# LoRA residual in split fp32: ScalarE's bank copies ahead of its casts, edge matmuls ahead of main ones in two pairs, weight sums in another order

## The chip, the core and the metric

One core of a Trainium2 chip runs the whole problem. The metric is the device time of one execution in microseconds; beside it stands one profiled execution, whose rows are read below. TensorE multiplies into eight PSUM banks, VectorE (DVE), ScalarE (ACT) and GpSimd (POOL) work on SBUF, and SyncE (SP) issues nearly all DMAs. Each engine runs its own instructions strictly in the order in which they are written, and waits on semaphores where the code says so.

## The reference

```python
result = jnp.einsum('bsd,od->bso', x, base_weight) + base_bias     # x: 128 x 64 x 1024
A, Bw = lora_A_w[adapter_ids], lora_B_w[adapter_ids]               # 32 adapters of rank 16
h = jnp.einsum('bsd,brd->bsr', x, A)
result = result + jnp.einsum('bsr,bor->bso', h, Bw)
return x + result
```

All of it is fp32 with 1024 columns in and out. The identity of the residual is added to the weight, so that x times (W + 1) is one product.

## The kernel before

**Tiles and pairs.** Two sequences of 64 rows make a tile of 128 rows, two tiles (t = 0, 1) a pair, and there are 32 pairs. Every fp32 factor is split into a high part, cast to the matmul's fp32r type by ScalarE (`xh`, `wh`), and a low remainder made by VectorE (`xl`, `wl1`, `wl2`). The weight's 1024 columns are a left half (main bank of 288 columns and edge bank with the other 224 and the columns of A) and a right half (bank right).

**Two kinds of pairs.** Pairs 0 and 1 run `plain`: every product of high and low parts on its own. From pair 2 on, `one_pair` runs in a loop, two pairs to a body, the last two written out behind it. It saves products with sums of the weight's parts (t1 to t4, made once, ahead of the loop) and of x's parts (s1 to s4, made for every pair). On TensorE such a pair is: product 1 (xh of tile 0 by wl1 into bank prod[0]), product 6 (s2 by t2 into prod[1]), product 7 (s3 by t3 into prod[0]), product 5 (s1 by t1 into prod[1]), the low matmuls of main and edge, the high ones of right, main and edge, and among these the transposition of h (L573, `turn_h`) and the products with B (`lora`). The names of the code's semaphores follow these numbers: p1_done, p6_done, p7_done, p5_done.

**How the banks are emptied in the loop.** ScalarE copies product 1 out of prod[0] (L551) and reports p1_kept; product 7 waits for that, since it starts prod[0] anew. VectorE adds product 6 to that copy (u2, L905), then product 7 (u3, L912), then product 5 twice (u4, L918, and L922). Product 5 waits for u2.

**What else stands in the engines' order for pair p.** ScalarE: the cast of the next pair's x, tile 0 (`high_x`, L461), the copy L551, the cast of tile 1, the casts of the next B (`high_b`, L477), then h and the next A. VectorE: the transposes of the next x (L708), u2, the transposes of the next B (L758), u3, the transposes of the next A, u4, L922, the sums s1 and s2 (L726, L732), the low halves of the next x (`low_x`, L717) and of the next B (`low_b`, L767), then `split_h` (L773 to L779), which makes what `turn_h` transposes, and the additions of the main, edge and right banks into the result. POOL: s3 (L433) and s4 (L442) of the next pair. SP: `read_b` of pair p, the loads of x of pair p + 2, `write_b` of pair p + 1 (L264, waits for `low_b`), the loads of A (L244) and B (L254) of pair p + 2 with their addresses read from SBUF, and the stores.

**Ahead of the loop.** `low_x` of a pair waits for `xl_used`, which TensorE reports after the last matmul that reads the old low half. In `plain`, main and edge matmuls alternate in one group of low ones and one of high ones; `h_done` follows the high group. After pair 0 ScalarE empties its banks by `keep_left` and `keep_second` (L490 to L499) and scales t1 (L532). `chunks` are the two halves of a weight sum. The loop on TensorE waits for all of t1 to t4.

Of the kernel before, what the change touches and what calls it, by code (L numbers as in the profile page):

```python
# [6 lines left out]
Q = 32  # L7
NQ = 4
KT = 8
R = 16  # L10
SPT = 2
HALF = 512
MAIN = 288
EDGE = HALF - MAIN
A2_AT = 0
H1_AT = 2 * Q
# [3 lines left out]
TINY = 2.0 ** -12  # L20
# [9 lines left out]
def lora_residual(nc, x, ids, weight, bias, lora_a, lora_b, out):  # L30
# [29 lines left out]
    with ExitStack() as ctx:  # L60
# [395 lines left out]
        def _(act):  # L456
# [6 lines left out]
            def high_a(p, t, first=False):  # L463
                act.wait_ge(a_is_turned, 2 * p + t + 1)
                if not first:
                    act.wait_ge(h_done[t], p)
                nc.scalar.copy(wh[:, :, AH_AT[t]], a_turned[:, t]).then_inc(ah_ready[t], 1)
# [11 lines left out]
            def keep_h_low(p, t):  # L479
                act.wait_ge(h_done[t], p + 1)  # L480
                nc.scalar.copy(h_low[:, t, :], edge[t][:, LOW_AT[t]]).then_inc(h_low_kept, 1)  # L481
# [38 lines left out]
            high_x(1, 1, 1, False)  # L520
            keep_h_low(0, 0)
            keep_h_low(0, 1)
            high_a(1, 0)
            high_a(1, 1)
            high_b(1, 0)
            high_b(1, 1)
            keep_left(0, 0)
            keep_second(0, 0)
            for c in range(2):
                act.wait_ge(t1_apart, c + 1)  # L530
                part = t1[:, KT // 2 * c:KT // 2 * (c + 1)]
                nc.scalar.mul(part, part.bitcast(F32), 1.0 / TINY).then_inc(t1_ready, 1)  # L532
            high_x(2, 0, 0)
            high_x(2, 0, 1)
            keep_h_low(1, 0)
            keep_h_low(1, 1)
            high_a(2, 0)
            high_a(2, 1)
            act.wait_ge(w_ready_pool, len(POOL_PANELS))
            high_a_again(2)  # L540
            high_b(2, 0)
            high_b(2, 1)
            keep_left(1, 1)
            keep_second(1, 1)

            def one_pair(p, b, i, one_more, two_more):
                if one_more:
                    high_x(p + 1, 1 - b, 0)
                act.wait_ge(p1_done, p - PLAIN + 1)
                act.wait_ge(stored[0][b], 16 * i)  # L550
                nc.scalar.copy(res[:, b, 0, 0:HALF], prod[0][:, :]).then_inc(p1_kept, 1)  # L551
                if one_more:
                    high_x(p + 1, 1 - b, 1)
                    high_b(p + 1, 0)
                    high_b(p + 1, 1)
                keep_h_low(p, 0)
                if one_more:
                    high_a(p + 1, 0)
                keep_h_low(p, 1)
                if one_more:  # L560
                    high_a(p + 1, 1)
                    high_a_again(p + 1)
# [4 lines left out]
        def _(pe):  # L567
# [15 lines left out]
                left = multiply(edge[t][:, EDGE_AT[t]], h_stat[0:rows, t], b_moving[0:rows, t, EDGE_COLS[t]], last=True)  # L583
                return left, multiply(right[t][:, :], h_stat[0:rows, t], b_moving[0:rows, t, RIGHT], last=True)

            def low_by_left(t, table, at, k):

                lo = at - H1_AT
                multiply(main[t][:, 0:MAIN], xl[:, t, k, :],
                         table[:, k, at + MAIN_COLS[t].start:at + MAIN_COLS[t].stop], first=k == 0)  # L590
                start = at + MAIN if t == 0 else at - Q
                return multiply(edge[t][:, EDGE_HIGH[t]], xl[:, t, k, :], table[:, k, start:start + EDGE + Q], first=k == 0)

            def high_by_left(b, t, k):

                multiply(main[t][:, 0:MAIN], xh[:, b, t, k, :],
                         wh[:, k, H1_AT + MAIN_COLS[t].start:H1_AT + MAIN_COLS[t].stop])
                start = H1_AT + MAIN if t == 0 else A2_AT
                return multiply(edge[t][:, 0:EDGE + 2 * Q], xh[:, b, t, k, :], wh[:, k, start:start + EDGE + 2 * Q])

            def plain(p, b):

                widths = [HALF // 2] * 2 if p == 0 else [HALF]
                at = 0
                for g, width in enumerate(widths):
                    for t in range(2):
                        if p == 0:
                            pe.wait_ge(w_ready, 2 * (g + 1))
                        if g == 0:
                            pe.wait_ge(xl_ready, 2 * p + t + 1)  # L610
                            if p > 0:
                                pe.wait_ge((first_ready, second_ready)[t], p)
                        bank = right[t][:, at:at + width]
                        high = slice(H2_AT + at, H2_AT + at + width)
                        for k in range(KT):
                            multiply(bank, xh[:, b, t, k, :], wh[:, k, high], first=g == 0 and k == 0)
                            mm = multiply(bank, xh[:, b, t, k, :], wl2[:, k, at:at + width])
                            multiply(bank, xl[:, t, k, :], wh[:, k, high])
                        if g == len(widths) - 1:
                            mm.then_inc(wl2_used, 1)  # L620
                    at += width
                if p == 0:
                    pe.wait_ge(w_ready, NW - len(POOL_PANELS))
                    pe.wait_ge(w_ready_pool, len(POOL_PANELS))
                for t in range(2):
                    pe.wait_ge(a_ready, 2 * p + t + 1)
                    if p > 0:
                        pe.wait_ge((left_kept, second_ready)[t], p)
                    for k in range(KT):
                        mm = low_by_left(t, wh, H1_AT, k)  # L630
                    mm.then_inc(xl_used[t], 1)
                    for k in range(KT):
                        multiply(edge[t][:, EDGE_AT[t]], xh[:, b, t, k, :], wl1[:, k, EDGE_COLS[t]])
                    if t == 1:
                        if p == 0:
                            pe.wait_ge(ident_ready, NQ + 1)
                        turn_h(p, 0)
                    for k in range(KT):
                        mm = high_by_left(b, t, k)
                        if t == 1 and k == 3:  # L640
                            left, whole = lora(p, 0)
                            left.then_inc(left_done, 1)
                            whole.then_inc(right_done, 1)
                    mm.then_inc(h_done[t], 1)
                    for k in range(KT):
                        multiply(main[t][:, 0:MAIN], xh[:, b, t, k, :], wl1[:, k, MAIN_COLS[t]])
                        if t == 1 and k == 4:
                            turn_h(p, 1)
                lora(p, 1)[1].then_inc(second_done, 1)

            def product(bank, stationary, moving):
# [11 lines left out]
            def one_pair(p, b, i, one_more, two_more):  # L663
# [10 lines left out]
                for t in range(2):  # L674
                    pe.wait_ge(xl_ready, 2 * p + t + 1)
                    pe.wait_ge(a_ready, 2 * p + t + 1)
                    if t == 1:
                        pe.wait_ge(ah_by_t4, seven)
                    pe.wait_ge((left_kept, second_ready)[t], p)
                    for k in range(KT):  # L680
                        mm = low_by_left(t, wh if t == 0 else t4, H1_AT if t == 0 else Q, k)
                    mm.then_inc(xl_used[t], 1)
                pe.wait_ge(first_ready, p)
                for t in range(2):
                    for k in range(KT):
                        multiply(right[t][:, :], xh[:, b, t, k, :], wh[:, k, H2_AT:H2_AT + HALF], first=k == 0)
                        mm = high_by_left(b, t, k)
                        if t == 1 and k == 4:
                            turn_h(p, 0)
                    mm.then_inc(h_done[t], 1)  # L690
# [12 lines left out]
        def _(dve):  # L703
# [166 lines left out]
            turn_x(2, 0)  # L870
            turn_x(2, 1)
            sums(2, 0, False)
            low_x(2, 0, 0)
            split_h(1, 0)
            keep_own(1, 0)
            dve.wait_ge(t2_ready, 2)
            for c in range(2):
                nc.vector.tensor_tensor(t4[:, chunks[c], Q:Q + HALF], wh[:, chunks[c], left_half].bitcast(F32),
                                        t2[:, chunks[c]].bitcast(F32), ALU.subtract).then_inc(t4_ready, 1)
            split_h(1, 1)  # L880
            dve.wait_ge(wl2_used, 4)
            nc.vector.scalar_tensor_tensor(t3[:, chunks[0]], wh[:, chunks[0], right_half].bitcast(F32), TINY,
                                           wl2[:, chunks[0]].bitcast(F32), ALU.mult, ALU.subtract).then_inc(t3_ready, 1)
            keep_own(1, 1)
            nc.vector.scalar_tensor_tensor(t3[:, chunks[1]], wh[:, chunks[1], right_half].bitcast(F32), TINY,  # L885
                                           wl2[:, chunks[1]].bitcast(F32), ALU.mult, ALU.subtract).then_inc(t3_ready, 1)
            low_x(2, 0, 1)
            turn_a(2, 0)
            low_a(2, 0)
# [79 lines left out]
```

## Time and profile before

| | us |
|---|---|
| median of 3 runs | 809.61 (807.72 to 810.72) |
| the profiled execution | 808.4 |
| its span, from the first to the last instruction | 806.7 |

| engine | busy us | share of the span |
|---|---|---|
| TensorE, matmuls | 739.9 | 92% |
| VectorE | 585.0 | 73% |
| GpSimd | 168.0 | 21% |
| ScalarE | 165.1 | 20% |

The span has two parts. Until about 127 us the weight is loaded, split and summed, and the pairs 0, 1 and 2 run with long waits of TensorE. From there on the same 23 us repeat for every pair. TensorE is nearly always busy in that part, but busy time of pipelined matmuls overlaps, so the table doesn't say how much of a pair is waiting: that is read from the starts of single groups.

### The profile page before, as it was taken

Reading aid. Unit: us, or ns where it says so; the run is one execution under the profiler, and the core shown is the slowest. Engines: PE = TensorE matmul, PEld = TensorE weight load, DVE = VectorE, ACT = ScalarE, POOL = GpSimd, SP = SyncE. Lnnn points to the kernel's source line nnn. Section 1 sums busy time; section 2 is a strip of 40 time slices with the busy share of each in tenths; the row PEclk is TensorE's granted clock in tenths of the full one; section 3 lists DMA queues with packets and bytes.
Section 4 is the critical chain, followed back from the end, with each engine's and each line's share of the span. In section 5 each row is a group of like instructions: output and inputs, shape, how many; then the busy total and the mean of one; then the engine's idle time right before and its main releaser. Section 6 shows DMA issues by size and latency. Waiting matters only on the chain. (4 is left out here: it accounts for less than half of the span.)

```text
span 806.7 us, 14538 instructions
## 1 busy us (share of the span) xinstructions
PE 739.9 (92%) x4192; PEld 649.1 (80%) x4192; DVE 585.0 (73%) x1151; ACT 165.1 (20%) x343; POOL 168.0 (21%) x114
## 2 busy tenths in 40 slices
PE   1769788999999999999999999999999999999997
PEld 1768677888888888888888888888888888888886
DVE  4966857777778777777887777778777777787752
ACT  2414122211212222112122211212222112122200
POOL 4602012212122221211222212122221121222210
PEclk9888798999999999999999999999999999999999
DMA  9635355556666555566665556666555566665541
GB/s 202 139 112 168 72 160 165 161 144 183 187 192 176 158 158 153 152 189 189 189 162 161 157 143 173 188 189 190 151 160 156 142 185 189 189 170 160 160 132 56
DMA packets 123347, 130.28 MB, mean 162 GB/s; under 512 B 12738, under 2 KB 106947, under 8 KB 123332
## 3 DMA queue, kind: packets, MB, share of 16 engines
q1 hardware_dynamic: 122756, 129.57, 57.8%
q10 hardware_dynamic: 576, 0.52, 0.3%
q8 instruction: 7, 0.11, 0.1%
q14 instruction: 8, 0.07, 0.0%
HBM read 79.70 MB, written 50.33 MB: 161 GB/s over the span
## 5 line engine op out<-in xcount | busy, mean ns | idle before, releaser
L569 PE MATMUL right<-wh,xh 128*128 128x512 f32 (+1 forms) x528 | 210.2, 398 | 23.1 <-DVE t L804 16.5
L569 PE MATMUL prod<-t,s 128*128 128x512 f32 x720 | 178.5, 398 | 22.2 <-ACT res L551 22.2
L569 PEld LDWEIGHTS prod<-t,s 128*128 128x128 f32 x720 | 135.1, 191 | 61.0 <-issue 33.6
L442 POOL TENSOR_TENSOR s<-xl,s 128x1024 fp32r<-128x1024 f32 x30 | 72.2, 2406 | 413.8 <-PE right L569 411.3
L569 PE MATMUL main<-wh,xh 128*128 128x288 f32 x512 | 151.4, 297 | 0.0
L569 PE MATMUL edge<-wh,xh 128*128 128x288 f32 x512 | 150.2, 295 | 0.0
L569 PEld LDWEIGHTS right<-wh,xh 128*128 128x128 f32 x528 | 101.6, 192 | 24.4 <-DVE t L804 16.5
L569 PEld LDWEIGHTS edge<-wh,xh 128*128 128x128 f32 x512 | 96.9, 189 | 21.3
L433 POOL TENSOR_TENSOR s<-xh 128x1024 fp32r<-128x1024 f32 x30 | 73.2, 2438 | 186.7 <-PE prod L569 150.2
L461 ACT CAST xh<-x_turned 128x1024 fp32r<-128x1024 f32 x64 | 67.4, 1054 | 148.4 <-DVE x_turned L708 148.2
L569 PEld LDWEIGHTS main<-wh,xh 128*128 128x128 f32 x512 | 97.1, 190 | 0.0
L481 ACT COPY h_low<-edge 128x32 f32<-128x32 f32 x64 | 11.8, 185 | 409.4 <-PE edge L569 409.4
L708 DVE STREAM_TRANSPOSE x_turned<-x_raw 128x1024 f32<-128x1024 f32 x64 | 75.6, 1218 | 7.9 <-DMA x_raw<-in_x 7.9
L569 PE MATMUL main<-wh,xl 128*128 128x288 f32 x272 | 70.4, 297 | 5.8 <-DVE wh L750 5.8
L717 DVE TENSOR_TENSOR xl<-x_turned,xh 128x1024 fp32r<-128x1024 f32 x64 | 75.5, 1217 | 0.1
L773 DVE TENSOR_TENSOR h_sum<-edge,h_low 128x32 f32<-128x32 f32 x64 | 12.2, 191 | 83.5 <-ACT h_low L481 83.5
L569 PE MATMUL edge<-wh,xl 128*128 128x256 f32 x272 | 69.6, 284 | 0.0
L569 PE MATMUL right<-wh,s 128*128 128x512 f32 x240 | 64.4, 407 | 0.0
L569 PE MATMUL prod<-wl,xh 128*128 128x512 f32 x240 | 61.5, 399 | 1.4 <-DVE t L885 1.4
L785 DVE TENSOR_TENSOR h_stat<-prod,own 96x128 fp32r<-96x128 f32 x64 | 18.4, 287 | 59.9 <-PE prod L573 59.7
L569 PE MATMUL main<-t,xl 128*128 128x288 f32 x240 | 61.2, 295 | 0.0
L569 PE MATMUL edge<-t,xl 128*128 128x256 f32 x240 | 60.9, 281 | 0.0
(82 smaller groups left out, 1055.3 us busy)
## 6 DMA issues: line engine op xcount, KB each, us to landing
x_raw<-in_x SPq DMA_DIRECT2D x256, 128.0 KB, 3.4
out<-res SPq DMA_DIRECT2D x64, 512.0 KB, 2.9
b_moving<-b_bounce SPq DMA_DIRECT2D x192, 128.0 KB, 3.3
b_bounce<-b_split SPq DMA_DIRECT2D x64, 256.0 KB, 2.5
a_raw<-in_L_cond_lora_A_w SPq DMA_DIRECT2D x128, 64.0 KB
b_raw<-in_L_cond_lora_B_w SPq DMA_DIRECT2D x128, 64.0 KB, 1.8
w_raw<-in_L_cond_base_weight SPq DMA_DIRECT2D x12, 256.0 KB, 10.8
w_raw<-in_L_cond_base_weight ACTq DMA_DIRECT2D x4, 128.0 KB, 5.2
```

The costliest lines, as they stand in the source:

```text
L433: nc.gpsimd.tensor_tensor(s3[:, :, :], xh[:, b, 0].bitcast(F32), xh[:, b, 1].bitcast(F32), ALU.subtract).then_inc(s3_ready, 1)
L442: nc.gpsimd.tensor_tensor(s4[:, :, :], xl[:, 0].bitcast(F32), s2[:, :, :].bitcast(F32), ALU.subtract).then_inc(s4_ready, 1)
L461: nc.scalar.copy(xh[:, b, t], x_turned[:, t]).then_inc(xh_ready, 1)
L481: nc.scalar.copy(h_low[:, t, :], edge[t][:, LOW_AT[t]]).then_inc(h_low_kept, 1)
L569: return nc.tensor.matmul(bank, stationary, moving, start=first, stop=last, skip_group_check=True)
L708: nc.vector.transpose(x_turned[:, t].rearrange("p j (k c) -> p k j c", c=Q), x_raw[:, t].rearrange("p k (j c) -> p k j c", c=Q),).then_inc ...
L717: nc.vector.tensor_tensor(xl[:, t], x_turned[:, t], xh[:, b, t].bitcast(F32), ALU.subtract).then_inc(xl_ready, 1)
L773: nc.vector.tensor_tensor(h_sum[:, t, :], edge[t][:, HIGH_AT[t]], h_low[:, t, :], ALU.add).then_inc(h_summed, 1)
L785: nc.vector.tensor_tensor(h_stat[0:3 * Q, t], prod[t][0:3 * Q, 0:P], own[0:3 * Q, :], ALU.mult).then_inc(h_stat_ready, 1)
```

## The change

Nothing is added or removed; three things are put in another order. (1) On ScalarE the copy of product 1 out of its bank stands ahead of both casts of the next x, and ahead of the loop `keep_left` and `keep_second` stand ahead of the casts of A and B; the casts of A and B of pair 1 now come behind the scaling of t1. (2) In `plain` the matmuls of the edge bank (low, `wl1`, high) all precede those of the main bank. `h_done` follows the last high edge matmul, `xl_used` the last low main one. (3) On VectorE, for pair 2, both halves of t3 come ahead of `split_h(1, 0)`, the two halves of t4 are apart, and `low_x(2, 0, 0)` comes behind `split_h(1, 1)`.

```diff
@@ scalar @@
             keep_h_low(0, 0)
             keep_h_low(0, 1)
-            high_a(1, 0)
-            high_a(1, 1)
-            high_b(1, 0)
-            high_b(1, 1)
             keep_left(0, 0)
             keep_second(0, 0)
             for c in range(2):
                 act.wait_ge(t1_apart, c + 1)
                 part = t1[:, KT // 2 * c:KT // 2 * (c + 1)]
                 nc.scalar.mul(part, part.bitcast(F32), 1.0 / TINY).then_inc(t1_ready, 1)
+            high_a(1, 0)
+            high_a(1, 1)
+            high_b(1, 0)
+            high_b(1, 1)
...
             keep_h_low(1, 1)
+            keep_left(1, 1)
+            keep_second(1, 1)
             high_a(2, 0)
...
             high_b(2, 1)
-            keep_left(1, 1)
-            keep_second(1, 1)
 
             def one_pair(p, b, i, one_more, two_more):
-                if one_more:
-                    high_x(p + 1, 1 - b, 0)
                 act.wait_ge(p1_done, p - PLAIN + 1)
...
@@ tensor, plain @@
-                        mm = low_by_left(t, wh, H1_AT, k)
-                    mm.then_inc(xl_used[t], 1)
-                    for k in range(KT):
-                        multiply(edge[t][:, EDGE_AT[t]], xh[:, b, t, k, :], wl1[:, k, EDGE_COLS[t]])
+                        edge_low(t, wh, H1_AT, k)
...
                     for k in range(KT):
-                        mm = high_by_left(b, t, k)
-                        if t == 1 and k == 3:
-                            left, whole = lora(p, 0)
-                            left.then_inc(left_done, 1)
-                            whole.then_inc(right_done, 1)
+                        multiply(edge[t][:, EDGE_AT[t]], xh[:, b, t, k, :], wl1[:, k, EDGE_COLS[t]])
+                    for k in range(KT):
+                        mm = edge_high(b, t, k)
                     mm.then_inc(h_done[t], 1)
                     for k in range(KT):
+                        mm = main_low(t, wh, H1_AT, k)
+                    mm.then_inc(xl_used[t], 1)
+                    if t == 1:
+                        left, whole = lora(p, 0)
+                        left.then_inc(left_done, 1)
+                        whole.then_inc(right_done, 1)
+                    for k in range(KT):
+                        main_high(b, t, k)
+                    if t == 1:
+                        turn_h(p, 1)
+                    for k in range(KT):
                         multiply(main[t][:, 0:MAIN], xh[:, b, t, k, :], wl1[:, k, MAIN_COLS[t]])
-                        if t == 1 and k == 4:
-                            turn_h(p, 1)
@@ vector @@
             sums(2, 0, False)
+            dve.wait_ge(wl2_used, 4)
+            for c in range(2):
+                nc.vector.scalar_tensor_tensor(t3[:, chunks[c]], wh[:, chunks[c], right_half].bitcast(F32), TINY,
+                                               wl2[:, chunks[c]].bitcast(F32), ALU.mult, ALU.subtract).then_inc(t3_ready, 1)
+            split_h(1, 0)
...
```

In the loop's TensorE code `low_by_left` and `high_by_left` are only split into their main and edge matmuls, called one after the other as before.

ScalarE at the start of the loop's body (`res<-prod` is the copy of product 1, `xh<-x_turned` a cast of the next x). Before:

```order
L461 CAST xh<-x_turned 128x1024
L549 REGISTER_ALU
L550 REGISTER_ALU
L551 COPY res<-prod 128x512
L458 REGISTER_ALU
L461 CAST xh<-x_turned 128x1024
```

After:

```order
L548 REGISTER_ALU
L549 COPY res<-prod 128x512
L458 ISA
L461 CAST xh<-x_turned 128x1024
L458 REGISTER_ALU
L461 CAST xh<-x_turned 128x1024
```

The copy has moved from between the two casts to ahead of both.

ScalarE between pair 0's h and pair 2's x (`t<-t` is the scaling of t1, `wh<-a_turned` and `b_split` the casts of A and B of pair 1). Before:

```order
L467 CAST wh<-a_turned 128x8x32 x2
L477 CAST b_split<-b_turned 128x256 x2
L490 COPY res<-main 128x288
L491 COPY res<-edge 128x224
L493 COPY res<-right 128x512
L497 COPY res<-main 128x288
L498 COPY res<-edge 128x224
L499 COPY res<-right 128x512
L532 ACTIVATE t<-t 128x2048 x2
L461 CAST xh<-x_turned 128x1024 x2
```

After:

```order
L490 COPY res<-main 128x288
L491 COPY res<-edge 128x224
L493 COPY res<-right 128x512
L497 COPY res<-main 128x288
L498 COPY res<-edge 128x224
L499 COPY res<-right 128x512
L528 ACTIVATE t<-t 128x2048 x2
L467 CAST wh<-a_turned 128x8x32 x2
L477 CAST b_split<-b_turned 128x256 x2
L461 CAST xh<-x_turned 128x1024 x2
```

The four casts of A and B have moved behind the six copies and the two scalings.

VectorE around the h of pair 1 (L732/L738 makes s2; `h_sum` to `h_split` is split_h, `h_stat` keep_own; the SCALAR_TENSOR_TENSOR `t<-wh,t` are halves of t3, the TENSOR_TENSOR ones halves of t4). Before:

```order
L732 SCALAR_TENSOR_TENSOR s<-xh,s 128x1024
L717 TENSOR_TENSOR xl<-x_turned,xh 128x1024
L773 TENSOR_TENSOR h_sum<-edge,h_low 128x32
L776 CAST h_split<-h_sum 128x32
L777 CAST h_split<-h_sum 128x32
L779 TENSOR_TENSOR h_split<-h_sum,h_split 128x32
L785 TENSOR_TENSOR h_stat<-prod,own 96x128
L878 TENSOR_TENSOR t<-wh,t 128x4x512 x2
L773 TENSOR_TENSOR h_sum<-edge,h_low 128x32
```

After:

```order
L738 SCALAR_TENSOR_TENSOR s<-xh,s 128x1024
L881 SCALAR_TENSOR_TENSOR t<-wh,t 128x2048 x2
L779 TENSOR_TENSOR h_sum<-edge,h_low 128x32
L782 CAST h_split<-h_sum 128x32
L783 CAST h_split<-h_sum 128x32
L785 TENSOR_TENSOR h_split<-h_sum,h_split 128x32
L885 TENSOR_TENSOR t<-wh,t 128x4x512
L791 TENSOR_TENSOR h_stat<-prod,own 96x128
L779 TENSOR_TENSOR h_sum<-edge,h_low 128x32
```

t3 has moved ahead of the first split_h, the first low_x of pair 2 behind the second, and half of t4 with it.

## Rows read from the trace of the kernel before

**Rows 1.** Waits: engine, line, waited for; us in total, times, longest.
```profile
PE prod L569 <- ACT res L551: 22.2, 29, 1.8
```
**Rows 2.** Timeline, TensorE, one pair: start, us, engine, line, operation, tile, count [idle before].
```profile
454.61 1.98 PE L569 MATMUL prod<-wl,xh 128*128 128x512 f32 x8
456.43 1.98 PE L569 MATMUL prod<-t,s 128*128 128x512 f32 x8
459.14 3.89 PE L569 MATMUL prod<-t,s 128*128 128x512 f32 x16 [0.74 <-ACT res L551]
```
**Rows 3.** Timeline, ScalarE, the same pair.
```profile
457.47 1.05 ACT L461 CAST xh<-x_turned 128x1024 fp32r<-128x1024 f32 x1 [4.79 <-DVE x_turned L708]
458.42 0.58 ACT L551 COPY res<-prod 128x512 f32<-128x512 f32 x1
```
**Rows 4.** Timeline, VectorE, the same pair.
```profile
456.20 2.36 DVE L708 STREAM_TRANSPOSE x_turned<-x_raw 128x1024 f32<-128x1024 f32 x2
...
460.59 0.67 DVE L758 STREAM_TRANSPOSE b_turned<-b_raw 128x256 f32<-128x256 f32 x1 [0.21 <-DMA b_raw<-in_L_cond_lora_B_w]
...
463.07 0.69 DVE L918 TENSOR_TENSOR res<-prod,res 128x512 f32<-128x512 f32 x1 [0.33 <-PE prod L569]
```
**Rows 5.** Timeline, TensorE, the first transposition of h in pairs 30 and 31.
```profile
775.09 0.27 PE L573 MATMUL prod<-ident,h_split 128*96 128x128 f32 x1
...
797.30 0.27 PE L573 MATMUL prod<-ident,h_split 128*96 128x128 f32 x1
```
**Rows 6.** Timeline, SP's queue: six of the thirty writes of B from 99 us on.
```profile
99.43 0.85 SPq L264 DMA_DIRECT2D b_bounce<-b_split  x2
...
121.72 0.83 SPq L264 DMA_DIRECT2D b_bounce<-b_split  x2
...
144.65 0.82 SPq L264 DMA_DIRECT2D b_bounce<-b_split  x2
...
446.42 0.83 SPq L264 DMA_DIRECT2D b_bounce<-b_split  x2
...
469.64 0.83 SPq L264 DMA_DIRECT2D b_bounce<-b_split  x2
...
771.43 0.81 SPq L264 DMA_DIRECT2D b_bounce<-b_split  x2
```
**Rows 7.** Timeline, VectorE, the second transpose of B in pairs 2 and 3.
```profile
113.27 0.70 DVE L758 STREAM_TRANSPOSE b_turned<-b_raw 128x256 f32<-128x256 f32 x1 [1.47 <-DMA b_raw<-in_L_cond_lora_B_w]
...
136.22 0.68 DVE L758 STREAM_TRANSPOSE b_turned<-b_raw 128x256 f32<-128x256 f32 x1 [0.93 <-DMA b_raw<-in_L_cond_lora_B_w]
```
**Rows 8.** Timeline, TensorE, the two longest waits between pair 0 and pair 3.
```profile
61.96 0.77 PE L569 MATMUL right<-wh,xh 128*128 128x512 f32 x1 [6.64 <-ACT res L493]
...
122.65 0.45 PE L573 MATMUL prod<-ident,h_split 128*96 128x128 f32 x1 [3.67 <-DVE h_split L779]
```
**Rows 9.** Timeline, ScalarE, ahead of the loop.
```profile
57.17 0.41 ACT L467 CAST wh<-a_turned 128x256 fp32r<-128x256 f32 x1 [5.79 <-DVE a_turned L745]
...
62.70 3.76 ACT L532 ACTIVATE t<-t 128x2048 fp32r<-128x2048 f32 x2
```
**Rows 10.** Timeline, VectorE, ahead of the loop.
```profile
64.70 4.49 DVE L868 TENSOR_TENSOR t<-wh,t 128x2048 fp32r<-128x2048 f32 x2 [3.45 <-ACT t L532]
...
73.84 3.31 DVE L732 SCALAR_TENSOR_TENSOR s<-xh,s 128x1024 fp32r<-128x1024 f32 x1
...
94.05 1.22 DVE L717 TENSOR_TENSOR xl<-x_turned,xh 128x1024 fp32r<-128x1024 f32 x1
```
**Rows 11.** Windows: length; busy us of PE, PEld, DVE, ACT, POOL; granted clock; DMA.
```profile
119.00:127.00 8.00, 4.35 (x15) 3.88 (x16) 5.00 (x16) 0.79 (x3) 0.00 (x0) 0.62 0.81 196
```
**Rows 12.** Timeline, POOL, the sums s3 and s4 of pair 2.
```profile
72.63 3.44 POOL L433 TENSOR_TENSOR s<-xh 128x1024 fp32r<-128x1024 f32 x1 [36.50 <-ACT xh L461]
78.53 2.40 POOL L442 TENSOR_TENSOR s<-xl,s 128x1024 fp32r<-128x1024 f32 x1 [2.45 <-DVE xl L717]
```
**Rows 13.** Line L254, SP: the loads of B, from issue to landing.
```profile
DMA to landing us min/median/max: 1.6/1.8/2.7
```

More of the change, by code:

```diff
@@ L552, in one_pair @@
                 if one_more:
+                    high_x(p + 1, 1 - b, 0)
                     high_x(p + 1, 1 - b, 1)
@@ L584, in lora, with main_low, edge_low, main_high @@
                 return left, multiply(right[t][:, :], h_stat[0:rows, t], b_moving[0:rows, t, RIGHT], last=True)
[L586 to L590, printed above, removed]
+            def main_low(t, table, at, k):
+                return multiply(main[t][:, 0:MAIN], xl[:, t, k, :],
+                                table[:, k, at + MAIN_COLS[t].start:at + MAIN_COLS[t].stop], first=k == 0)
+            def edge_low(t, table, at, k):
                 start = at + MAIN if t == 0 else at - Q
                 return multiply(edge[t][:, EDGE_HIGH[t]], xl[:, t, k, :], table[:, k, start:start + EDGE + Q], first=k == 0)
-            def high_by_left(b, t, k):
-                multiply(main[t][:, 0:MAIN], xh[:, b, t, k, :],
-                         wh[:, k, H1_AT + MAIN_COLS[t].start:H1_AT + MAIN_COLS[t].stop])
+            def main_high(b, t, k):
+                return multiply(main[t][:, 0:MAIN], xh[:, b, t, k, :],
+                                wh[:, k, H1_AT + MAIN_COLS[t].start:H1_AT + MAIN_COLS[t].stop])
+            def edge_high(b, t, k):
                 start = H1_AT + MAIN if t == 0 else A2_AT
@@ L680, in one_pair @@
                     for k in range(KT):
-                        mm = low_by_left(t, wh if t == 0 else t4, H1_AT if t == 0 else Q, k)
+                        main_low(t, wh if t == 0 else t4, H1_AT if t == 0 else Q, k)
+                        mm = edge_low(t, wh if t == 0 else t4, H1_AT if t == 0 else Q, k)
                     mm.then_inc(xl_used[t], 1)
@@ L686, in one_pair @@
                         multiply(right[t][:, :], xh[:, b, t, k, :], wh[:, k, H2_AT:H2_AT + HALF], first=k == 0)
-                        mm = high_by_left(b, t, k)
+                        main_high(b, t, k)
+                        mm = edge_high(b, t, k)
                         if t == 1 and k == 4:
@@ L872, in _ @@
             sums(2, 0, False)
-            low_x(2, 0, 0)
[L874 to L883, printed above, removed]
+            dve.wait_ge(wl2_used, 4)
[3 more added lines that the diff above has]
+            split_h(1, 0)
+            dve.wait_ge(t2_ready, 2)
+            nc.vector.tensor_tensor(t4[:, chunks[0], Q:Q + HALF], wh[:, chunks[0], left_half].bitcast(F32),
+                                    t2[:, chunks[0]].bitcast(F32), ALU.subtract).then_inc(t4_ready, 1)
+            keep_own(1, 0)
+            split_h(1, 1)
+            low_x(2, 0, 0)
             keep_own(1, 1)
-            nc.vector.scalar_tensor_tensor(t3[:, chunks[1]], wh[:, chunks[1], right_half].bitcast(F32), TINY,
-                                           wl2[:, chunks[1]].bitcast(F32), ALU.mult, ALU.subtract).then_inc(t3_ready, 1)
+            nc.vector.tensor_tensor(t4[:, chunks[1], Q:Q + HALF], wh[:, chunks[1], left_half].bitcast(F32),
+                                    t2[:, chunks[1]].bitcast(F32), ALU.subtract).then_inc(t4_ready, 1)
             low_x(2, 0, 1)
```

## The prediction

> **What bounds the kernel now.** I read the waits first, then one pair of the loop engine by engine, then the SP queue, then the 120 us ahead of the loop. The waits show one repeated stall of TensorE: 22.2 us in 29 parts behind ScalarE's copy L551 [rows 1]. In the pair that begins at 454.61 the reader is to see that product 6 starts at 456.43 and product 7 only at 459.14, after a wait of 0.74 us [rows 2]. Product 7 overwrites bank prod[0], which L551 empties. That bank was full when product 1 ended, about 2.0 us into the pair, but ScalarE first casts the next x (L461): the cast waits for VectorE's transpose, begun at 456.20 [rows 4], starts at 457.47, and the copy follows at 458.42 [rows 3]. The copy is not slow, it stands behind a cast that nobody needs yet.
>
> What a pair costs without that stall can be read off too. The last pair has no next x, so no cast stands ahead of its copy: from the first transposition of h in pair 30 to that in pair 31 it takes 797.30 − 775.09 = 22.21 us [rows 5]. In the middle of the loop a pair takes 469.64 − 446.42 = 23.22 us [rows 6]. So the stall costs TensorE 1.01 us a pair, more than its 0.74 us of idle time, because the matmul pipeline has to fill again.
>
> **A second loop runs beside TensorE.** SP writes the split B of the next pair (L264), then issues the loads of A and B of the pair after it (L244, L254). VectorE transposes that B (L758); in its program order the additions u3 and u4, the sums, the two low halves of x and the low half of B (L767) stand behind this transpose, and L767 releases the next L264. That is a closed ring, one turn per pair. Its SP half is 446.42 to 460.59 = 14.17 us; VectorE waited 0.21 us for the DMA there, so it is the DMA's own time [rows 4, 6]. Its VectorE half is 113.27 to 121.72 = 8.45 and 136.22 to 144.65 = 8.43 us in two pairs in which no wait for TensorE lies inside it [rows 6, 7]. From 460.59 to 469.64 it is 9.05 us, with a wait of 0.33 us for product 5 in it [rows 4, 6]; I put the rest down to u3, which needs product 7. So the ring takes 14.17 + 8.43 = 22.60 us by itself. Today's 23.22 us hide it, TensorE's 22.21 would not.
>
> **The change, part by part.** *The copy ahead of the cast, in the loop.* The cast now waits for product 1 (2.0 us into the pair) and a copy of 0.58 us; its input is ready at about 2.8 us (456.20 and half of the two transposes' 2.36 us), so the first cast starts where it did and the second sooner. Nothing behind them on ScalarE moves back. prod[0] is free at about 2.7 us and product 6 ends at 3.65 us: product 7 no longer waits. What is late next: u2 needs both x transposes, which end 3.95 us into the pair, and passes over as much as L551, some 0.7 us. Product 5 starts 5.45 us into the pair, so 0.8 us are to spare. Then comes the transposition of h, behind L767 in VectorE's order. Today it follows L264 by 775.09 − 771.43 = 3.66 us; it can follow by 0.93 us, as at 121.72 and 122.65 [rows 5, 6, 8]. TensorE gains 0.39 us a pair on the ring, has used up these 2.7 us after some seven pairs, and then waits there.
>
> So the ring sets the loop. From the L264 at 99.43 to that at 771.43 it takes 672.0 us and 29 turns now. After: 22.29 and 22.93 us for the first two turns, which TensorE did not hold up [rows 6], then 27 × 22.60 = 610.2; sum 655.4. With the 3.66 us at the end shrinking to 0.93: 672.0 − 655.4 + 2.73 = 19.3 us gained. TensorE alone would have gained 28 × 1.01 = 28.3.
>
> *The work ahead of the loop.* What counts there is when the ring starts, so the L264 at 99.43, which waits for VectorE; TensorE's stalls matter little, since it waits 3.67 us for VectorE at 122.65 in any case [rows 8]. In pair 0 the low main matmuls come later, with them xl_used, for which VectorE's low_x(1) waits with split_h behind it; the edge matmuls bring h sooner, and pair 0 ends about where it did, at 61.96 − 6.64 = 55.3. ScalarE then empties the banks at once, the 6.64 us stall goes [rows 8], and pair 1 starts near 55. ScalarE's two multiplications of t1 (3.76 us [rows 9]) follow its copies, from about 56.0 to 59.7. But the casts of A of pair 1 now stand behind them and start at 59.7 instead of 57.17 [rows 9], 2.5 us later, and VectorE's low_a, turn_b and low_b queue behind those. Today VectorE is done with them 3.45 us ahead of 64.70, at 61.25, and waits for the multiplications [rows 10]; now it is done at 63.8 and starts t2 there: 0.9 us gained. t2, the transposes and the sums are as before, so s2 (73.84 + 3.31 [rows 10]) ends at 76.2. Now both halves of t3 stand ahead of split_h: at 2.2 us a half (4.49 for two of t2 [rows 10]) to 80.6, split_h to 81.4. TensorE is there from about 73 and waits some 8 us, a new stall in place of the old one. The sixteen matmuls behind it pass over as many columns as product 1, 1.8 us, and twice that at the lower clock, which the stage after the wait of 3.67 us shows for most of its time (0.62 granted [rows 11]): the second h is ready near 85.4, split_h and low_x end at 87.6. That low_x releases POOL's fourth sum, 2.40 us [rows 12], to about 90.1, and t4's second half is due at about 89.1, in the middle of it.
>
> POOL and VectorE hold each other up in such places: a sum of POOL took 3.44 us against the other's 2.40, and s2, begun inside it, ended 1.1 us after it [rows 10, 12]. So I let t4's second half start at 90.1 and low_x(2) at 92.3 instead of 94.05 [rows 10]: 1.75 us gained. Without the hold-up it is 2.8 us, with TensorE at its upper clock some 3.4 us; as the lower bound I take 0, if as much again slides elsewhere. (The Trainium skill, "SBUF — State Buffer", § Who interferes with whom, says that a VectorE instruction with two SBUF inputs and a GpSimd instruction that reads SBUF contend, the second one blocking until the first is done. By that rule the gain here is 1.75, by free sharing 2.8; the rows agree with the rule.)
>
> Sum against the profiled execution, 808.4 us with a span of 806.7: 19.3 + 1.75 = 21.1 us gained, 787.3. The median of the runs shown, 809.6, is 1.2 us above the profiled execution, so 788.5.
>
> **The rivals.** *TensorE sets the loop.* The ring might be shorter than I think: its first turn took 22.29 us [rows 6], nearly TensorE's 22.21. Against it: that turn ran ahead of the loop's body, with fixed addresses on SP. Gain 28.3 + 1.75 = 30.0, time 779.6. (The Trainium skill, "Perfetto Trace Analysis", § Optimization Strategy, asks to find the gaps on the engine to be optimized and make what blocks it start sooner; if closing the gap is all there is to it, this rival's time follows. The trace bears that out for the last pair alone.)
>
> *The ring is longer.* Its second turn took 22.93 us, with an SP half of 136.22 − 121.72 = 14.50 [rows 6, 7]. Against it: that was the body's first pass, and the turn in mid-loop has 14.17. Then 27 × 0.33 = 8.9 us are lost again: 797.4.
>
> *Slower than before.* With the ring tight, SP's spare time ahead of L264 goes and its DMAs stand closer together. The loads of B land in 1.8 us, at most in 2.7 [rows 13]. If all of them landed in 2.7, the ring would take 23.5 us: 27 × 0.9 = 24.3 us lost against 21.1 gained, 812; it decides from a landing of 2.6 us, and at 2.8 the time is over 814. Against it: no more bytes move, and the neighbours on the queue are the same.
>
> *The stall only moves.* If product 5 came to wait for u2 by what product 7 no longer waits, the loop would keep its 23.2 us: 809.6 − 1.75 = 808. Against it: the 0.8 us to spare, and the last pair, which shows nothing of the kind.
>
> **How the numbers follow.** Forecast, a ring of 22.6 us: 0.62 (785 to 793, from 0.1 us a turn and 0 to 3.4 us ahead of the loop). TensorE sets the loop 0.15, longer ring 0.14, stall only moves 0.05, slower 0.04. The likeliest gives 788.5. The range takes in the longer ring and reaches past the first rival's 779.6, 778.5 to 797.5; some 0.15 is left out, with what spreads around these times. A measurement of this kernel can tell 0.5% (4 us) from no change: faster 0.91, same 0.05, slower 0.04.
>
> **What would show it.** Right: no wait of TensorE for ScalarE's copy in the loop; instead waits of about 0.4 us a pair at the first transposition of h, for h_split, from about pair 9 on; VectorE waiting some 3 us a pair for the DMA of B; L264 rows 22.6 us apart; the L264 of 99.43 near 97.7; one stall of TensorE of some 8 us that ends near 81 and one of some 7 us that ends near 121. Wrong: L264 rows 22.2 apart and no wait at h (first rival), 22.9 apart (second), a landing of 2.6 us (third), product 5 waiting for u2 (fourth). The prediction fails most easily on the ring's 22.60 us: each 0.1 us of it is 2.7 us of the result.

## The result, and the profile after

The changed kernel takes 788.01 us, the median of 4 runs (787.01 to 789.31), against 809.7 us (807.72 to 810.72) for the kernel before in the same session: a ratio of 0.9736, 95% interval 0.9712 to 0.976, 21.7 us gained. I had forecast 788.5. The sum came out within half a microsecond, but two of its terms did not: they missed in opposite directions.

The profiled execution of the changed kernel took 789.31 us (span 787.6), the slowest of its four. The gain between the two profiled executions is therefore 19.1 us, and the traces can account for that much only. Parts 1 and 4 of the page (busy time; the chain that ended last, by engine and by line):

```profile
PE 733.2 (93%) x4192; PEld 646.6 (82%) x4192; DVE 576.8 (73%) x1151; ACT 171.8 (22%) x343; POOL 167.8 (21%) x114
...
SPq 39%; DVE 27%; issue 17%; DMA 8%; PE 6%; DVEq 1%; ACT 1%; POOL 0%; ACTq 0%; POOLq 0%
SPq L227 19%; SPq L244 11%; DVE xl L723 9%; DMA b_raw<-in_L_cond_lora_B_w 7%; SPq L254 5%; DVE s L732 5%; DVE a_turned L751 3%; SPq L264 3%; DVE res L918 2%; DVE res L924 2%; PE edge L568 2%; PE main L568 2%; DMA w_raw<-in_L_cond_base_weight 2%; DVE b_split L773 1%; PE right L568 1%
```

The reader is to see the contradiction: TensorE is busy 93% of the span and has 6% of the chain. The chain runs over SP's queue, the load of B and VectorE, so over the ring. Its largest line, L227, is SP reading from SBUF which adapters to load: 19% of the span, near 5 us of each turn, more than the issuing of the loads of A (L244). No run here shortens these reads. Line numbers have moved by a few: `turn_h` is L572, the copy L549, the transpose of B L764, `low_b` L773, `low_x` L723, `split_h` ends in L785.

The waits of TensorE and of VectorE that matter (columns as in [rows 1]):

```profile
PE prod L572 <- DVE h_split L785: 22.7, 26, 8.3
...
DVE b_turned L764 <- DMA b_raw<-in_L_cond_lora_B_w: 107.3, 58, 8.5
```

TensorE no longer waits for ScalarE's copy at all; the 22.2 us of [rows 1] are gone. In their place stand 26 waits at the transposition of h. Three of them, 0.44, 8.28 and 7.49 us, lie in pairs 0 to 2, so the 23 waits from pair 3 on share 22.7 − 16.2 = 6.5 us, 0.28 each on the mean. VectorE waits 107.3 us for loads of B.

SP's queue, the ring's starts at its beginning, in mid-loop and at its end:

```profile
96.20 0.84 SPq L264 DMA_DIRECT2D b_bounce<-b_split  x2
118.63 0.82 SPq L264 DMA_DIRECT2D b_bounce<-b_split  x2
...
128.57 4.22 SPq L254 DMA_DIRECT2D b_raw<-in_L_cond_lora_B_w  x4
142.86 0.83 SPq L264 DMA_DIRECT2D b_bounce<-b_split  x2
...
437.55 0.83 SPq L264 DMA_DIRECT2D b_bounce<-b_split  x2
...
447.25 3.03 SPq L254 DMA_DIRECT2D b_raw<-in_L_cond_lora_B_w  x4
...
460.15 0.82 SPq L264 DMA_DIRECT2D b_bounce<-b_split  x2
...
482.81 0.83 SPq L264 DMA_DIRECT2D b_bounce<-b_split  x2
...
755.04 0.81 SPq L264 DMA_DIRECT2D b_bounce<-b_split  x2
```

VectorE in the turn that begins at 437.55, the two transposes of B:

```profile
449.70 0.67 DVE L764 STREAM_TRANSPOSE b_turned<-b_raw 128x256 f32<-128x256 f32 x1 [2.11 <-DMA b_raw<-in_L_cond_lora_B_w]
451.71 0.67 DVE L764 STREAM_TRANSPOSE b_turned<-b_raw 128x256 f32<-128x256 f32 x1 [1.34 <-DMA b_raw<-in_L_cond_lora_B_w]
```

TensorE, the first transposition of h in pairs 1, 2 and 3, in mid-loop and in pair 30:

```profile
80.09 0.45 PE L572 MATMUL prod<-ident,h_split 128*96 128x128 f32 x1 [8.28 <-DVE h_split L785]
...
119.56 0.45 PE L572 MATMUL prod<-ident,h_split 128*96 128x128 f32 x1 [7.49 <-DVE h_split L785]
...
143.79 0.32 PE L572 MATMUL prod<-ident,h_split 128*96 128x128 f32 x1 [0.51 <-DVE h_split L785]
...
438.48 0.31 PE L572 MATMUL prod<-ident,h_split 128*96 128x128 f32 x1 [0.31 <-DVE h_split L785]
...
755.98 0.32 PE L572 MATMUL prod<-ident,h_split 128*96 128x128 f32 x1 [0.24 <-DVE h_split L785]
```

This is the ring closed. One turn is 460.15 − 437.55 = 22.60 us, of which SP and its DMAs have 451.71 − 437.55 = 14.16 and VectorE 8.44; the next is 22.66. The mean of the last 27 turns is (755.04 − 142.86) / 27 = 22.67. The transposition of h follows the write of B by 0.93 us in mid-loop and 0.94 at the end, where it followed by 3.66 at [rows 5, 6]. All the room that TensorE had is used up.

### The profile page after: what moved, and what is told of

It is laid out like the page before. It is cut to its first block, busy times and chain, and to the rows that moved or that the text cites. A ratio compares the mean times of both kernels' runs of the same rounds, so it can differ in the third digit from the quotient of the medians.

```text
span 787.6 us, 14538 instructions
## 1 busy us (share of the span) xinstructions
PE 733.2 (93%) x4192; PEld 646.6 (82%) x4192; DVE 576.8 (73%) x1151; ACT 171.8 (22%) x343; POOL 167.8 (21%) x114
## 4 chain that ended last, share of the span: by engine, by line
SPq 39%; DVE 27%; issue 17%; DMA 8%; PE 6%; DVEq 1%; ACT 1%; POOL 0%; ACTq 0%; POOLq 0%
SPq L227 19%; SPq L244 11%; DVE xl L723 9%; DMA b_raw<-in_L_cond_lora_B_w 7%; SPq L254 5%; DVE s L732 5%; DVE a_turned L751 3%; SPq L264 3%; DVE res L918 2%; DVE res L924 2%; PE edge L568 2%; PE main L568 2%; DMA w_raw<-in_L_cond_base_weight 2%; DVE b_split L773 1%; PE right L568 1%
## 5 line engine op out<-in xcount | busy, mean ns | idle before, releaser
L568 PE MATMUL prod<-t,s 128*128 128x512 f32 x720 | 169.1, 390 | 0.7 <-DVE res L911 0.7
L568 PE MATMUL edge<-wh,xh 128*128 128x288 f32 x512 | 147.7, 298 | 0.0
L568 PE MATMUL main<-wh,xh 128*128 128x288 f32 x512 | 147.0, 296 | 0.0
L764 DVE STREAM_TRANSPOSE b_turned<-b_raw 128x256 f32<-128x256 f32 x64 | 42.7, 675 | 107.3 <-DMA b_raw<-in_L_cond_lora_B_w 107.3
L568 PEld LDWEIGHTS main<-wh,xh 128*128 128x128 f32 x512 | 95.3, 189 | 0.1
L723 DVE TENSOR_TENSOR xl<-x_turned,xh 128x1024 fp32r<-128x1024 f32 x64 | 75.5, 1217 | 3.5 <-PE main L568 3.5
L568 PE MATMUL edge<-wh,xl 128*128 128x256 f32 x272 | 65.6, 285 | 5.8 <-DVE wh L756 5.8
L568 PE MATMUL main<-wh,xl 128*128 128x288 f32 x272 | 65.9, 294 | 0.0
L568 PE MATMUL right<-wh,s 128*128 128x512 f32 x240 | 63.8, 404 | 0.0
L568 PEld LDWEIGHTS edge<-wh,xl 128*128 128x128 f32 x272 | 49.8, 191 | 7.2 <-issue 6.0
```

The source lines that it names most:

```text
L568: return nc.tensor.matmul(bank, stationary, moving, start=first, stop=last, skip_group_check=True)
L723: nc.vector.tensor_tensor(xl[:, t], x_turned[:, t], xh[:, b, t].bitcast(F32), ALU.subtract).then_inc(xl_ready, 1)
L764: nc.vector.transpose(b_turned[:, t].rearrange("p (c o) -> p o c", c=Q), b_raw[:, t].rearrange("p s (o r) -> p o s r", r=R),).then_inc(b_i ...
```

## The experiments

My theory: the copy alone frees TensorE in the loop, and the ring over SP and VectorE takes over as the loop's bound, so that the rest of the change only sets when the ring starts. Rivals: TensorE sets the loop, and the rest is VectorE's waiting that costs nothing; or the stall has only moved.

**Each half alone.** First, the kernel before with nothing but the loop's copy moved:

```diff
-                if one_more:
-                    high_x(p + 1, 1 - b, 0)
                 act.wait_ge(p1_done, p - PLAIN + 1)
                 ...
                 nc.scalar.copy(res[:, b, 0, 0:HALF], prod[0][:, :]).then_inc(p1_kept, 1)
                 if one_more:
+                    high_x(p + 1, 1 - b, 0)
                     high_x(p + 1, 1 - b, 1)
```

> The kernel before with only the loop's order of ScalarE changed (copy of product 1 ahead of both casts). If the ring of SP and VectorE sets the loop: 27 turns of about 22.67 us as in the changed kernel, the first two near 22.3 and 22.9, the start of the ring unmoved at 99.4: some 17 us gained, 792 to 793, and waits of TensorE at the first transposition of h. If TensorE alone set the loop: 28 x 1.01 = 28 us gained, 781. If the gain came from the work ahead of the loop: 809.

792.01 us, a ratio of 0.9788 (0.9771 to 0.9804). Second, the changed kernel with only this edit undone:

> The changed kernel with the loop's copy put back behind the first cast; the plain pairs, the weight sums and ScalarE's order ahead of the loop stay changed. If only the start of the ring counts there: the first write of B near 96.2 instead of 99.4, so about 3 us gained, 806 to 807. If TensorE's removed stall of 6.6 us and its clock count: 800 or less.

805.95 us, 0.9961 (0.9946 to 0.9975). The two gains, 17.3 and 3.4 us (by the sessions' 809.31), add up to 20.7 of the 21.7. In the copy's kernel the stall of [rows 8] behind ScalarE ahead of the loop is still there, and the waits at h have come all the same (waits of TensorE):

```profile
PE prod L572 <- DVE h_split L778: 12.6, 17, 6.3
PE right L568 <- ACT res L493: 7.6, 1, 7.6
```

So the two parts act in different places, and the loop's gain is the ring's 17, not the 27 to 28 of TensorE's own pace. The stall didn't just move: then the copy alone would have left some 809 us. (In the changed kernel TensorE waits for u2, L911, a single time, for 0.7 us.)

**Cutting the ring.** The write of B on SP waits for `low_b`; the loads of the pair after next stand behind it, though they don't need it. In both kernels the loads of B were put ahead of the write:

```diff
+                if two_more:
+                    load_b(p + 2, 0)
+                    load_b(p + 2, 1)
                 if one_more:
                     write_b(p + 1, 0)
                     write_b(p + 1, 1)
                 if two_more:
                     load_a(p + 2, 0)
                     load_a(p + 2, 1)
-                    load_b(p + 2, 0)
-                    load_b(p + 2, 1)
```

> The changed kernel with SP's loads of B issued ahead of the write of B in each pair of the loop, so that the ring is cut and nothing else moves. If the ring sets the loop: pairs of 22.2 us, no waits of TensorE at the transposition of h from pair 3 on, some 12 us less than the changed kernel: 775 to 777. If the waits at h have another cause: 788, unchanged.

> The same edit of SP in the kernel before. If the ring was hidden there by 0.6 us a pair: no change, 808.5 to 811. If the loads of B were on the path there too: some 10 us less.

776.82 us, 0.9598 (0.9582 to 0.9614), with the change, and 809.68 us, 1.0001 (0.9988 to 1.0014), without it. The same edit is worth 11.2 us where the theory has the ring as the bound, and nothing where TensorE's 23.22 us hide it. The chain of the changed kernel with the ring cut (part 4 of its page):

```profile
PE 87%; DVE 5%; SPq 3%; issue 2%; DMA 2%; ACT 1%; POOL 0%; DVEq 0%; ACTq 0%; POOLq 0%
PE prod L569 27%; PE right L569 23%; PE main L569 18%; PE edge L569 17%; DMA w_raw<-in_L_cond_base_weight 2%; SPq L212 1%; PE prod L573 1%; SPq L227 1%; DVE xl L724 1%; DVE t L882 1%; DVE s L739 0%; SPq L234 0%; DVE t L892 0%; SPq L244 0%; DVE t L875 0%
```

Only now is it TensorE's, 87%. Its pace, between the first transposition of h in pair 3 and that in pair 31:

```profile
143.54 0.27 PE L573 MATMUL prod<-ident,h_split 128*96 128x128 f32 x1
...
765.78 0.27 PE L573 MATMUL prod<-ident,h_split 128*96 128x128 f32 x1
```

28 pairs in 622.24 us, 22.22 a pair: the 22.21 of the last pair of the kernel before [rows 5] is what TensorE needs everywhere. 27 turns of 22.67 − 22.22 = 0.45 us are 12.2, about the 11.2 won.

**Lengthening the ring.** The opposite edit, two 64-byte DMAs on SP between the write of B and the loads, in both kernels:

```diff
...
                 if two_more:
+                    for n in range(2):
+                        sp.dma_start(spare[n:n + 1, :], ids_in[0:1, 0:16]).then_inc(spare_moved, 16)
                     load_a(p + 2, 0)
...
```

> The changed kernel with two tiny DMAs (64 bytes each, to a spare place in HBM) issued by SP between the write of B and the loads of A in every pair that loads; nothing waits for them but the end. Each costs SP about 0.37 us of issuing. If the ring sets the loop, all of it shows: 27 x 0.75 = 20 us more, 806 to 809. If SP's time is not on the path: 788.

> The same two DMAs in the kernel before. There 0.62 us a pair hide the ring, so of the 0.75 us only about 0.13 a pair remain, 27 x 0.13 = 4 us, and 2.7 us of distance to the transposition of h are used up first: 809 to 813. If SP's issuing costs the same wherever it stands: 20 us more, 829.

With the change 807.36 us, 0.9979 (0.9967 to 0.9992): 19.4 us of its gain are gone. Without it 811.52 us, 1.0022 (1.0008 to 1.0036): 2.3 us lost. SP's queue with the change and the longer ring, the first and the last write of B in 27 turns:

```profile
141.69 0.82 SPq L266 DMA_DIRECT2D b_bounce<-b_split  x2
...
773.03 0.81 SPq L266 DMA_DIRECT2D b_bounce<-b_split  x2
```

The mean of these 27 turns is (773.03 − 141.69) / 27 = 23.38 us: 0.71 more than without the two DMAs, and 27 × 0.71 = 19.2 us, which the changed kernel pays in full. The old one pays little, since its 23.22 cover most of a ring of 23.4. This also prices the slower rival: a ring of 23.4 undoes nearly the whole change.

**What set the ring's start.** Two experiments take parts of the change back in the stretch ahead of the loop. One puts the weight sums into the old order:

```diff
@@ vector, pair 2 @@
             sums(2, 0, False)
-            dve.wait_ge(wl2_used, 4)
-            for c in range(2):
-                nc.vector.scalar_tensor_tensor(t3[:, chunks[c]], ...)
+            low_x(2, 0, 0)
             split_h(1, 0)
...
-            low_x(2, 0, 0)
```

> The changed kernel with the weight sums on VectorE back in the order of before. Followed on VectorE as in the prediction, with split_h for pair 1 ahead of t3 again: TensorE waits some 5 instead of 8 us there, POOL's fourth sum falls ahead of t4's halves by about 1 us, and low_x of the second tile starts near 88.4 instead of 90.8: the first write of B 2.4 us sooner, 785 to 786.5. If the new order of the sums is worth something: 790 or more.

786.06 us, 0.9719 (0.9703 to 0.9735). The other gives the plain pairs their old order on TensorE, main and edge alternating:

```diff
@@ tensor, plain @@
                     for k in range(KT):
-                        edge_low(t, wh, H1_AT, k)
+                        main_low(t, wh, H1_AT, k)
+                        mm = edge_low(t, wh, H1_AT, k)
+                    mm.then_inc(xl_used[t], 1)
...
+                        main_high(b, t, k)
                         mm = edge_high(b, t, k)
...
```

> The changed kernel with TensorE's order in the two plain pairs as before (main and edge matmuls in turns, h after both), all else changed. On VectorE's path: pair 0 ends about 1.3 us later and h of pair 1 comes some 1 us later after the stall, so the first write of B starts near 98.5 instead of 96.2: 790 to 791. If the edge matmuls' order makes no difference to the ring's start: 788.

789.36 us, 0.9758 (0.9745 to 0.9771), a little under the 790 to 791 I expected. Both intervals overlap that of the change (0.9712 to 0.976), so the times alone decide neither. The traces do it better, by the row of ScalarE's scaling of t1 and the first write of B behind it. ScalarE in the changed kernel:

```profile
54.92 3.74 ACT L528 ACTIVATE t<-t 128x2048 fp32r<-128x2048 f32 x2
58.55 0.41 ACT L467 CAST wh<-a_turned 128x256 fp32r<-128x256 f32 x1
```

The same scaling, and SP's first write of B in the loop's ring, with the weight sums back:

```profile
54.73 3.74 ACT L528 ACTIVATE t<-t 128x2048 fp32r<-128x2048 f32 x2
```

```profile
94.47 0.82 SPq L264 DMA_DIRECT2D b_bounce<-b_split  x2
```

And with the plain order back:

```profile
55.99 3.73 ACT L528 ACTIVATE t<-t 128x2048 fp32r<-128x2048 f32 x2
```

```profile
97.61 0.82 SPq L264 DMA_DIRECT2D b_bounce<-b_split  x2
```

From the scaling to the ring's start it takes 96.20 − 54.92 = 41.28 us with the whole change; the three other kernels here that are the same up to the loop show 41.27 to 41.30. With the old weight sums it takes 39.74: this third part of the change costs 1.5 us. With the old plain order it takes 41.62, and the scaling itself starts at 55.99 against 54.56 to 55.93 in four kernels with the new order (mean 55.13): so the second part brings some 0.3 + 0.9 = 1.2 us, the larger part of it less sure, by that spread.

Rows closer by bear the larger part out: TensorE's first low matmul of pair 0 and its last product with B. In the changed kernel:

```profile
36.39 2.05 PE L568 MATMUL edge<-wh,xl 128*128 128x256 f32 x8 [5.82 <-DVE wh L756]
...
53.47 0.40 PE L568 MATMUL right<-b_moving,h_stat 98*128 98x512 f32 x1
```

With the plain order back:

```profile
36.30 0.58 PE L568 MATMUL main<-wh,xl 128*128 128x288 f32 x1 [5.83 <-DVE wh L754]
...
54.51 0.43 PE L568 MATMUL right<-b_moving,h_stat 98*128 98x512 f32 x1
```

That is 53.47 − 36.39 = 17.08 us against 18.21. The seven kernels here with the new plain order take 16.62 to 17.82 us (mean 17.15), the five with the old one 17.61 to 18.46 (mean 18.18): pair 0 is some 1.0 us shorter, though the two groups overlap a little.

Where the 1.5 us go is seen on VectorE, from s2 to the `low_x` that ends the chain. In the changed kernel:

```profile
71.76 3.25 DVE L738 SCALAR_TENSOR_TENSOR s<-xh,s 128x1024 fp32r<-128x1024 f32 x1
...
79.95 2.29 DVE L885 TENSOR_TENSOR t<-wh,t 128x2048 fp32r<-128x2048 f32 x1
...
84.43 0.19 DVE L779 TENSOR_TENSOR h_sum<-edge,h_low 128x32 f32<-128x32 f32 x1 [1.99 <-ACT h_low L481]
...
87.38 0.29 DVE L791 TENSOR_TENSOR h_stat<-prod,own 96x128 fp32r<-96x128 f32 x1 [1.10 <-PE prod L572]
87.59 3.32 DVE L891 TENSOR_TENSOR t<-wh,t 128x2048 fp32r<-128x2048 f32 x1
90.83 1.21 DVE L723 TENSOR_TENSOR xl<-x_turned,xh 128x1024 fp32r<-128x1024 f32 x1
```

With the weight sums back:

```profile
71.56 3.24 DVE L738 SCALAR_TENSOR_TENSOR s<-xh,s 128x1024 fp32r<-128x1024 f32 x1
...
76.08 2.32 DVE L782 CAST h_split<-h_sum 128x32 fp32r<-128x32 f32 x1
78.31 0.17 DVE L783 CAST h_split<-h_sum 128x32 fp32r<-128x32 f32 x1
...
79.25 0.29 DVE L791 TENSOR_TENSOR h_stat<-prod,own 96x128 fp32r<-96x128 f32 x1 [0.54 <-PE prod L572]
...
89.08 1.22 DVE L723 TENSOR_TENSOR xl<-x_turned,xh 128x1024 fp32r<-128x1024 f32 x1
```

90.83 − 71.76 = 19.07 against 89.08 − 71.56 = 17.52. With the new order VectorE has made its sums too early and stands idle for 1.99 and 1.10 us while TensorE and ScalarE make the second h; with the old one it idles 0.54 and has work left. That is 2.55 us more. GpSimd's fourth sum holds it up by 1.03 us in the new order (3.32 against 2.29) and by 2.15 in the old one (2.32 against 0.17), which gives 1.1 back.

**Past both kernels.** The ring cut in its first turn too, by moving the two `load_b(3, ...)` ahead of the `write_b(2, ...)` that precede the loop on SP:

> The changed kernel with the loads of B ahead of the write of B in the loop and also for pair 3, ahead of the loop. If the ring's start is what holds pair 2, the wait of 7.5 us at its transposition of h goes, with the lower clock behind it: 9 to 10 us less than with the loop's edit alone, 766 to 768. If pair 2 waits for something else: 776.

773.31 us, 0.9552 (0.9534 to 0.9569). This missed: 5 to 7 us less gained than I expected. VectorE, pair 2:

```profile
104.34 0.51 DVE L752 STREAM_TRANSPOSE a_turned<-a_raw 128x128 f32<-128x128 f32 x2 [3.58 <-DMA a_raw<-in_L_cond_lora_A_w]
107.63 0.50 DVE L752 STREAM_TRANSPOSE a_turned<-a_raw 128x128 f32<-128x128 f32 x2 [2.78 <-DMA a_raw<-in_L_cond_lora_A_w]
```

B is there, but the loads of A were left behind the write, and VectorE waits 6.4 us for them. Hence the last kernel: loads of A and B of pair 3 both ahead of that write, the ring cut in the loop, and the weight sums in the old order:

```diff
+            load_a(3, 0)
+            load_a(3, 1)
+            load_b(3, 0)
+            load_b(3, 1)
             write_b(2, 0)
             write_b(2, 1)
-            load_a(3, 0)
-            load_a(3, 1)
-            load_b(3, 0)
-            load_b(3, 1)
...
```

> The ring cut in the loop, the loads of A and then B of pair 3 ahead of the write of B of pair 2, and the weight sums in the order of before. From e7: the waits of VectorE for A in pair 2 go, the stall at its transposition of h shrinks from 3.8 to about 2 us, and 2 us come from the sums: 769 to 770. If A was not what pair 2 waited for: 771 to 772, the sums alone.

767.32 us, 0.9481 (0.9466 to 0.9495): 20.7 us below the changed kernel, 2 to 3 below what I expected. TensorE at the first transposition of h of pairs 1, 2, 3 and 31:

```profile
79.39 0.45 PE L573 MATMUL prod<-ident,h_split 128*96 128x128 f32 x1 [7.16 <-DVE h_split L786]
...
112.13 0.32 PE L573 MATMUL prod<-ident,h_split 128*96 128x128 f32 x1 [0.98 <-DVE h_split L786]
...
134.44 0.27 PE L573 MATMUL prod<-ident,h_split 128*96 128x128 f32 x1
...
756.62 0.27 PE L573 MATMUL prod<-ident,h_split 128*96 128x128 f32 x1
```

The wait of 7.49 us in pair 2 has shrunk to 0.98, pair 3 begins 143.54 − 134.44 = 9.1 us sooner than with the loop's ring alone cut, and from there 28 pairs take 622.18 us as before. The long wait at pair 1, 7.16 us, is still there.

## Why the prediction was right, and where it was not

**The stall and what causes it: held.** No wait for the copy is left, and with the ring cut a pair takes TensorE 22.22 us against the 22.21 worked out. That the refilling of the matmul pipeline makes up the 0.27 us between the 0.74 of idle time and the 1.01 of loss is not shown: no run separates it.

**The ring as the loop's bound: held, and shown from both sides.** Cutting it gains 11.2 us with the change and nothing without; lengthening it costs 19.4 with and 2.3 without. The waits at h came with 0.17 to 0.51 us each, where I had put 0.4. They came from pair 3 on and not from about pair 9: the long second turn, 24.23 us (below), used up TensorE's room at once (143.79 − 142.86 = 0.93 us in pair 3 already). Without it the waits begin in pair 9 with the copy alone, in pair 7 with the weight sums back and in pair 5 with the plain order back. VectorE's waits for B in the turn above are 2.11 + 1.34 = 3.45 us; I had "some 3". The first rival, 779.6, falls: closing TensorE's gaps gave the full gain only after SP's queue was rearranged too, 776.82 with the loop's ring cut. The Trainium skill, "Perfetto Trace Analysis", § Optimization Strategy, asks to find the engine's gaps and to make what they wait for start sooner; here that had to be done twice, for the copy and then, behind the gaps at h, for the loads of B.

**The slower rival: not seen.** It needed loads of B that land in 2.6 us throughout. In the changed kernel they land in 1.8 us in the median as before, though one took longer than any before (least, median, most):

```profile
DMA to landing us min/median/max: 1.7/1.8/3.4
```

**The ring's length: mis-sized by a little.** Forecast 22.60, measured 22.67 as the mean of 27 turns, 22.64 in the kernel with the copy alone. I took one turn's SP half, 14.17, for all; turns of 22.60 and of 22.66 stand side by side in the trace. 27 × 0.07 = 1.9 us less gained. The second rival's 22.93 a turn is not seen.

**The ring's first two turns: one of them off.** I had 22.29 and 22.93; the profiled execution shows 22.43 and 24.23. In the second the issues of the loads of B took 4.22 us where the turn at 437.55 has 3.03: one of the four took 1.51 us, against a median of 0.33. In the five other kernels here with an unaltered ring the second turn is 22.88 to 23.28, so 24.23 belongs to this execution more than to the kernel. Its 1.3 us are as much as the profiled execution lies above the median (789.31 against 788.01). Whether the other three executions lack this long turn no trace here tells.

**The start of the ring: the term that failed.** I put 1.75 us on it, with 0 to 3.4 as bounds; it is 99.43 − 96.20 = 3.23. Four kernels here have the old order up to the loop, their first writes at 99.14 to 100.50 (mean 99.66), and four the new one, 95.86 to 97.20 (mean 96.41): 3.25. The step that failed is "pair 0 ends about where it did". I had let the late low main matmuls and the early edge matmuls cancel; they don't: by the rows above pair 0 is some 1.0 us shorter, and the plain order alone brings about 1.2 us at the ring's start. With the old plain order the ring starts at 97.61, where I had 97.7.

After that the chain ahead of the loop ran as worked out, only sooner (t2 at 62.61, the other steps in the rows of VectorE and ScalarE above):

| step | forecast | measured |
|---|---|---|
| casts of A of pair 1 | 59.7 | 58.55 |
| t2 | 63.8 | 62.61 |
| end of s2 | 76.2 | 75.0 |
| low_x(2) | 92.3 | 90.83 |

Of the 1.5 us at the end, 1.1 are there at the first step. The two long stalls of pairs 1 and 2, forecast as "some 8 us" ending near 81 and "some 7 us" ending near 121, were 8.28 us ending at 80.09 and 7.49 ending at 119.56.

**GpSimd holding up t4: held.** GpSimd's fourth sum in the changed kernel:

```profile
86.36 2.41 POOL L442 TENSOR_TENSOR s<-xl,s 128x1024 fp32r<-128x1024 f32 x1 [12.43 <-DVE xl L723]
```

The second half of t4, begun inside it at 87.59, takes 3.32 us where the first half took 2.29. The sum's remaining time at that point is 86.36 + 2.41 − 87.59 = 1.18, so the half ran as if it had stood behind the sum. That is what the Trainium skill, "SBUF — State Buffer", § Who interferes with whom, says of two-input VectorE work and GpSimd, and the 1.03 us agree with it. What I had not worked out is that VectorE would stand idle for 3.09 us around the second h in the new order; that the old order is held up by GpSimd even more, I had not seen either.

**The sum.** From the forecast's 21.1 us: 1.5 more at the start, 1.9 less on 27 turns, 1.3 + 0.1 less on the first two, and the end of the loop as worked out (0.94 for 0.93), gives 19.3 against the 19.1 between the profiled executions. The median's 21.7 came that close to the forecast because the start's miss covers the ring's. That is luck, not precision: the interval of the ratio alone is 2 us wide to each side.

## What to carry to other kernels

Before a stall of the busiest engine is taken out, look for closed rings through the other queues, where a load waits behind a write that waits for the last load's result, and compare each turn with the period that would remain: here a ring of 22.6 us stood 0.6 us below the old period and 0.4 above the new one. The cheapest test is to reorder the ring's queue in both kernels: worth nothing in one and 11 us in the other, it names the bound. Then follow everything that stood behind the moved write, since a load left there can become the next wait, as A's did here.

## What the runs showed that I had not expected

A cast of 32 columns on VectorE took 2.32 us and its twin 0.17, in the kernel with the old weight sums. GpSimd there:

```profile
76.02 2.34 POOL L442 TENSOR_TENSOR s<-xl,s 128x1024 fp32r<-128x1024 f32 x1 [2.30 <-DVE xl L723]
```

The sum ran until 78.36, and the cast begun at 76.08, just after it, ended at 78.40. (The Trainium skill, "SBUF — State Buffer", § Who interferes with whom, counts copies and casts among what can contend with GpSimd; these rows agree.)

The loads of A matter too once those of B stand ahead of the write: VectorE waited 6.4 us for them in pair 2, which the forecast for that kernel had left out. Moving them as well, with the weight sums back, gave another 6.0 us (773.31 to 767.32); no run separates A's part of it. Two 64-byte DMAs, which move next to nothing, cost 0.71 us of a turn by being issued on SP's queue at that place. And kernels with identical orders up to the loop start their ring within a spread of 1.4 us, but from ScalarE's scaling of t1 to that start they agree within 0.03 us: measured from a row close by, an order's price of 1.5 us could be read where the whole time could not show it.
